# A graph convolution and mixture-of-experts kernel: routing chain, slot table and the first scatter-adds rewritten

## The diff under test

The exponential goes to a buffer of its own, so that the selection works on the logits less their maximum; the softmax sum and the weights come after the membership is handed to TensorE, whose counts are in bf16, with -1 for "row at or below" so that the scan's inclusive result needs no subtraction. The scan has zeros ahead of it in place of copies, the running sum over the experts takes three doubling steps, and the padding rows are masked once by a large negative number. The tile product of every chunk is on VectorE. The scatter-adds 1 to 3 take the same gate as the others; since a wait on zero isn't used, four scatter-adds with out-of-range indices raise each counter by 16 first. Left out of the diff are declarations, constants made on GpSimd and the same +16 in two waits of ScalarE.

```diff
--- before.py
+++ after.py
@@ -176,7 +176,13 @@
         DX = D + 4
         T8 = NT * NX
         XN = late(2 * CH * DX)
-        prob, sel1, sel2, sA, sB = [late(T8) for _ in range(5)]
+        PAD = 32 * NX
+        prob, sel1, sel2, expd = [late(T8) for _ in range(4)]
+        padded = [late(PAD + T8) for _ in range(2)]
+        pad_a, pad_b = [a[:, 0:PAD] for a in padded]
+        sA, sB = [a[:, PAD:PAD + T8] for a in padded]
+        ends = [late(2 * NX) for _ in range(2)]
+        member = prob[:, 0:-(-T8 // 2)].bitcast(BF16)[:, 0:T8]
         pos, texp_f, texp_i, tile_past = late(2 * NT), late(FT), late(FT, I32), late(FT)
...
                     first_weights(n)
                 for u in range(4):
-                    sp.wait_ge(added_out[u], 16 * len(range(u, FT, 4)))
+                    sp.wait_ge(added_out[u], 16 * len(range(u, FT, 4)) + 16)

...
@@ -627,15 +638,6 @@
                     chain(g.tensor_tensor(texp_f[:, :], texp_f[:, :], tile_past[:, :], ALU.add))
                 g.tensor_copy(texp_i[:, :], texp_f[:, :]).then_inc(b1_turned, 1)

-                for c in range(2 * NCH):
-                    if c % HOTS == 0:
-                        continue
-                    rows, at, node = hot_parts(c)
-                    pool.wait_ge(hot_at, c + 1)
-                    g.tensor_tensor(node[:, :, 1], at.rearrange("p n t -> p t n"),
-                                    tile_b[:, rows].unsqueeze(2).broadcast_to([P, CH, FT]), ALU.mult).then_inc(hot_tile, 1)
-
-
                 for n in range(2):
                     pool.wait_ge(xn_stored[n], 16 * SLOT_CH[n])
...
@@ -652,16 +654,20 @@
                 def scatter_add(n):
                     u = n % 4
                     pool.wait_ge(ys_ready, n + 1)
-                    if n >= 4:
+                    if n >= 1:
                         other = pool.value_load(gate_i[0:1, n:n + 1], min_val=0, max_val=16)
                     for earlier in range(max(0, n - 3), n):
-                        pool.wait_ge(added_out[earlier % 4], 16 if earlier < 4 else other + 16 * (earlier // 4))
-                    if n > 4:
+                        pool.wait_ge(added_out[earlier % 4], other + 16 * (earlier // 4) + 16)
+                    if n >= 1:
                         pool.sem_inc(may_add, 1)
                     pool.indirect_dma_start(out, bass.IndirectOffsetOnAxis(slot_i[:, n:n + 1], 0),
                                             ys[:, u * D:(u + 1) * D], None, bounds_check=N - 1, oob_is_err=False,
                                             compute_op=ALU.add).then_inc(added_out[u], 16)

+                for u in range(4):
+                    pool.indirect_dma_start(out, bass.IndirectOffsetOnAxis(no_row[:, 0:1], 0), zeros[:, :], None,
+                                            bounds_check=N - 1, oob_is_err=False,
+                                            compute_op=ALU.add).then_inc(added_out[u], 16)
                 pool.wait_ge(slots_set, 1)
                 for n in range(XLEAD):
...
                     if c + 2 < NCH:
                         norm_x(c + 2)
                 act.wait_ge(lmax_set, 1)
-                a.activation(prob[:, :], prob[:, :], ACT.Exp).then_inc(exp_done, 1)
+                a.activation(expd[:, :], prob[:, :], ACT.Exp).then_inc(exp_done, 1)
+                act.wait_ge(lmax_set, 2)
+                a.activation(second_exp[:, :], cw2[:, :], ACT.Exp).then_inc(exp_done, 1)


...
                 tt(by_tile(prob), bank(2, T8).rearrange("p (t e) -> p t e", e=NX), per_expert(gb), ALU.add)
                 chain(v.tensor_reduce(red[:, :], by_tile(prob), AX_X, ALU.max))
                 v.tensor_tensor(by_tile(prob), by_tile(prob), per_tile(red), ALU.subtract).then_inc(lmax_set, 1)
+                dve.wait_ge(lmax_set, 1)
+                by_choice = choice.rearrange("p (t k) -> p t k", k=4)
+                chain(v.scalar_tensor_tensor(out=by_tile(sA), in0=by_tile(prob), scalar=0.0, in1=per_expert(rank8),
+                                             op0=ALU.is_equal, op1=ALU.mult))
+                chain(v.tensor_reduce(red[:, :], by_tile(sA), AX_X, ALU.max))
+                v.tensor_scalar(by_choice[:, :, 1], red[:, :], -1.0, float(NX), ALU.mult, ALU.add)
+                tt(by_tile(sel1), by_tile(sA), per_tile(red), ALU.is_equal)
                 dve.wait_ge(exp_done, 1)
-                chain(v.tensor_reduce(red[:, :], by_tile(prob), AX_X, ALU.add))
+                chain(v.scalar_tensor_tensor(out=prob[:, :], in0=sel1[:, :], scalar=-3e38, in1=prob[:, :],
+                                             op0=ALU.mult, op1=ALU.add))
+                v.tensor_reduce(cw2[:, :], by_tile(prob), AX_X, ALU.max).then_inc(lmax_set, 1)
+                dve.wait_ge(lmax_set, 2)
+                tt(by_tile(sA), by_tile(prob), per_tile(cw2), ALU.is_equal)
+                tt(by_tile(sA), by_tile(sA), per_expert(rank8), ALU.mult)
+                chain(v.tensor_reduce(red[:, :], by_tile(sA), AX_X, ALU.max))
+                v.tensor_scalar(by_choice[:, :, 3], red[:, :], -1.0, float(NX), ALU.mult, ALU.add)
+                tt(by_tile(sel2), by_tile(sA), per_tile(red), ALU.is_equal)
+                tt(member, sel1[:, :], sel2[:, :], ALU.add)
+                v.scalar_tensor_tensor(out=member[:, T8 - NX:T8], in0=member[:, T8 - NX:T8], scalar=keep_row[:, 0:1],
+                                       in1=member[:, T8 - NX:T8], op0=ALU.mult, op1=ALU.mult).then_inc(member_set, 1)
+
+                v.memset(pad_a, 0.0)
+                v.memset(pad_b, 0.0)
+                v.memset(ends[0], 0.0)
+                v.memset(ends[1], 0.0)
+                chain(v.tensor_reduce(red[:, :], by_tile(expd), AX_X, ALU.add))
                 chain(v.reciprocal(cw1[:, :], red[:, :]))
-                tt(by_tile(prob), by_tile(prob), per_tile(cw1), ALU.mult)
-
-                for sel, cw in ((sel1, cw1), (sel2, cw2)):
-                    chain(v.tensor_reduce(cw[:, :], by_tile(prob), AX_X, ALU.max))
-                    tt(by_tile(sA), by_tile(prob), per_tile(cw), ALU.is_equal)
-                    tt(by_tile(sA), by_tile(sA), per_expert(rank8), ALU.mult)
-                    chain(v.tensor_reduce(red[:, :], by_tile(sA), AX_X, ALU.max))
-                    k = 0 if sel is sel1 else 2
-                    by_choice = choice.rearrange("p (t k) -> p t k", k=4)
-                    v.tensor_copy(by_choice[:, :, k], cw[:, :])
-                    v.tensor_scalar(by_choice[:, :, k + 1], red[:, :], -1.0, float(NX), ALU.mult, ALU.add)
-                    tt(by_tile(sel), by_tile(sA), per_tile(red), ALU.is_equal)
-                    if sel is sel1:
-                        chain(v.scalar_tensor_tensor(out=prob[:, :], in0=sel1[:, :], scalar=-2.0, in1=prob[:, :],
-                                                     op0=ALU.mult, op1=ALU.add))
+                v.tensor_copy(by_choice[:, :, 0], cw1[:, :])
+                dve.wait_ge(exp_done, 2)
+                v.tensor_tensor(by_choice[:, :, 2], second_exp[:, :], cw1[:, :], ALU.mult)
                 v.tensor_copy(dscr[:, :], zeros[:, 0:1]).then_inc(choice_set, 1)

-                chain(v.memset(valid[:, :], 1.0))
-                chain(v.tensor_scalar(valid[:, NT - 1:NT], not_pad[:, 0:1], 1.0, None, ALU.add))
-                tt(sA[:, :], sel1[:, :], sel2[:, :], ALU.add)
-                v.tensor_tensor(by_tile(prob), by_tile(sA), per_tile(valid), ALU.mult).then_inc(member_set, 1)
-
                 dve.wait_ge(rank_done, 1)
-                chain(v.tensor_copy(sA[:, :], bank(4, T8)))
-                now, then, shift = sA, sB, 1
+                chain(v.tensor_copy(padded[0][:, PAD:PAD + T8], bank(4, T8)))
+                now, then, shift = padded[0], padded[1], 1
                 while shift < NT:
-                    v.tensor_copy(then[:, 0:shift * NX], now[:, 0:shift * NX])
-                    tt(then[:, shift * NX:T8], now[:, shift * NX:T8], now[:, 0:T8 - shift * NX], ALU.add)
+                    tt(then[:, PAD:PAD + T8], now[:, PAD:PAD + T8], now[:, PAD - shift * NX:PAD + T8 - shift * NX], ALU.add)
                     now, then, shift = then, now, 2 * shift
-
-                chain(v.tensor_scalar(cap[:, :], now[:, T8 - NX:T8], float(P - 1), None, ALU.add))
-                chain(v.tensor_copy(cap_i[:, :], cap[:, :]))
+                now, then = now[:, PAD:PAD + T8], then[:, PAD:PAD + T8]
+
+                chain(v.tensor_scalar(cap_i[:, :], now[:, T8 - NX:T8], float(P - 1), None, ALU.add))
                 chain(v.tensor_scalar(cap_i[:, :], cap_i[:, :], -P, None, ALU.bitwise_and))
-                chain(v.tensor_copy(endx[:, :], cap_i[:, :]))
-                chain(v.tensor_copy(cap[:, :], endx[:, :]))
-                for e in range(1, NX):
-                    tt(endx[:, e:e + 1], endx[:, e - 1:e], cap[:, e:e + 1], ALU.add)
+                v.tensor_copy(cap[:, :], cap_i[:, :])
+                chain(v.tensor_copy(ends[0][:, NX:2 * NX], cap_i[:, :]))
```

(63 more changed lines are left out.)

## The computation

```python
# x (6250, 256); 100000 edges sorted by dst; D = 256, H = 512, 8 experts
x = x + gnn(layernorm(x), edges, edge_weight, ...)      # two graph convolutions, batch norm, relu
xf = layernorm(x)
probs = softmax(xf @ gate_w + gate_b)
top2_vals, top2_idx = top_k(probs, 2)
cw = zeros(N, 8); cw[row, top2_idx] += top2_vals        # weights as the softmax gives them
acc = 0
for e in range(8):                                      # float32 throughout
    h = gelu(xf @ W1[e] + b1[e])
    acc += cw[:, e:e+1] * (h @ W2[e] + b2[e])
out = x + acc
```

## Where the time went without the edit

| | |
|---|---|
| median of 3 runs | 2367.47 us (2364.4 to 2367.82) |
| profiled execution, its own time | 2368.72 us |
| its span | 2366.9 us |
| busy PE / DVE / ACT / POOL | 1929.2 / 933.9 / 424.3 / 1640.3 us |
| logits complete, VectorE starts on them | 1874.02 us |
| ScalarE's expert rows ahead of its first chunk product, end | 1901.18 us |
| last chunk of the slot table read | 1946.68 us |
| first gather starts | 1948.85 us |
| hidden layer of one tile at full clock (L1712) | 1.95 us |
| from tile to tile in the expert loop | 3.73 us |

### One profiled run, no edit

One profiled execution on the slowest core, in us unless ns is written; L12 is line 12 of the kernel. 1 busy time (PEld: TensorE's weight loads), 2 busy tenths in 40 slices (PEclk: granted clock), 3 DMA queues, 4 the chain that ended last, 5 costly groups with the idle time before them and its releaser, 6 DMA issues.

```text
span 2366.9 us, 30342 instructions
## 1 busy us (share of the span) xinstructions
PE 1929.2 (82%) x8788; PEld 1404.6 (59%) x8789; DVE 933.9 (39%) x2605; ACT 424.3 (18%) x1136; POOL 1640.3 (69%) x1654
## 2 busy tenths in 40 slices
PE   1044593999999998768999999999965639999997
PEld 1044352666566666545666666666644528999997
DVE  7999310222222235413233323323348763333332
ACT  1800100000000001100000000000025553444443
POOL 0777777777777777766777777777739255666665
PEclk7555796999999999968999999999985559999999
DMA  9994542666666645535666666665671236888895
GB/s 321 341 333 133 191 125 69 204 202 204 191 200 206 202 148 152 151 103 174 194 186 197 194 194 186 196 201 182 191 230 63 78 119 171 210 212 206 210 215 125
DMA packets 289125, 438.37 MB, mean 185 GB/s; under 512 B 41058, under 2 KB 224587, under 8 KB 288875
## 3 DMA queue, kind: packets, MB, share of 16 engines
q1 hardware_dynamic: 207979, 268.31, 35.1%
q0 software_dynamic: 79296, 166.47, 27.6%
q10 hardware_dynamic: 1728, 2.13, 0.3%
HBM read 341.71 MB, written 95.99 MB: 185 GB/s over the span
## 4 chain that ended last, share of the span: by engine, by line
POOL 54%; issue 18%; PE 17%; DVE 7%; DMA 2%; ACT 1%; SPq 0%; POOLq 0%; DVEq 0%; ACTq 0%
POOL arena L586 43%; POOL pair_weights L571 11%; PE psum L1712 7%; PE psum L1720 7%; PE psum L1703 1%; DMA out_dram<-ACC 1%; DVE edge_cols L1240 1%; DVE stats L1246 1%; DVE X L1243 1%; DMA rows_for_experts<-ACC 1%; DMA arena<-conv_rows,edge_cols 0%; PE psum L1661 0%; DVE ACC L1349 0%; DVE ACC L1235 0%; DVE ACC L954 0%
## 5 line engine op out<-in xcount | busy, mean ns | idle before, releaser
L586 POOL DMA_INDIRECT arena<-conv_rows,edge_cols x1064 | 1012.2, 951 | 339.9 <-issue 323.8
L1536 PE MATMUL psum<-arena,X 128*128 128x448 f32 x1960 | 820.5, 545 | 41.4 <-DMA arena<-pair_weights 28.5
L1586 PE MATMUL psum<-arena 128*128 128x256 f32 x2128 | 582.8, 393 | 96.2 <-DMA arena<-conv_rows,edge_cols 91.0
L1586 PEld LDWEIGHTS psum<-arena 128*128 128x128 f32 x2128 | 405.7, 196 | 310.4 <-issue 255.4
L1536 PEld LDWEIGHTS psum<-arena,X 128*128 128x128 f32 x1960 | 374.7, 192 | 267.3 <-issue 218.2
L1170 DVE TENSOR_TENSOR ACC<-ACC,psum 128x256 f32 x76 | 32.0, 422 | 897.4 <-PE psum L1554 897.4
L571 POOL DMA_INDIRECT pair_weights<-scale_b,mean_b x252 | 252.4, 1002 | 133.7 <-issue 76.5
L1149 DVE TENSOR_SCALAR arena<-iota,edge_cols 128x128 f32<-128x128 f32 x1064 | 281.0, 361 | 0.4 <-DVE ACC L1076 0.2
L661 POOL DMA_INDIRECT out_dram<-ACC x105 | 166.4, 1585 | 108.9 <-DMA out_dram<-ACC 77.5
L740 ACT ACTIVATE arena<-psum 128x256 f32<-128x256 f32 x76 | 29.0, 382 | 1021.6 <-PE psum L1586 1021.6
L1712 PE MATMUL psum<-ACC,arena 128*128 128x128 f32 x1680 | 208.4, 278 | 0.2 <-DVE ACC L1382 0.2
(11 more groups left out here) (301 smaller groups left out, 1398.3 us busy)
## 6 DMA issues: line engine op xcount, KB each, us to landing
arena<-pair_weights SPq DMA_DIRECT2D x469, 224.0 KB, 3.4
arena<-in_L_ffn_W_dram SPq DMA_DIRECT2D x113, 512.0 KB, 4.7
pair_weights<-zeros SPq DMA_DIRECT2D x5, 10976.0 KB, 73.2
arena<-conv_rows,edge_cols POOLq DMA_INDIRECT x1064, 2.9
conv_rows<-X SPq DMA_DIRECT2D x13, 896.0 KB, 5.9
X<-in_x_dram SPq DMA_DIRECT2D x12, 896.0 KB, 11.2
rows_for_experts<-ACC SPq DMA_DIRECT2D x7, 910.0 KB, 4.2
out_dram<-X SPq DMA_DIRECT2D x6, 896.0 KB
```

What stands on the lines that cost most here:

```text
L586: pool.indirect_dma_start(G[:, n * D:(n + 1) * D], None, y_tab[layer], bass.IndirectOffsetOnAxis(srcT[:, t:t + 1], 0)).then_inc(gathered[n ...
L1536: ins = m.matmul(bank(6 + c, BW), X[:, t * D + c * P:t * D + (c + 1) * P], table, start=(t == 0), stop=(t == NT - 1))
L1586: ins = m.matmul(bank(2 * (k % 2), D), S[:, n * P:(n + 1) * P], G[:, n * D:(n + 1) * D], start=(j == 0), stop=(j == GT - 1))
```

## A guess before measuring

Dependent steps from the last logit matmul to the first expert tile add directly to the end; TensorE bounds the expert loop behind. Gains 8 + 7 + 5.5 = 20.5 us, less about 1, give 19.5 us: 2348 us, range 2341 to 2356.

## On the chip

Change in run time: -0.33%.

| | before | after |
|---|---|---|
| median of 8 runs each | 2367.05 us | 2360.47 us |
| lowest to highest | 2364.4 to 2371.24 us | 2354.88 to 2363.68 us |
| profiled execution: its time, its span | 2368.72, 2366.9 us | 2363.68, 2361.9 us |

The ratio is 0.9967, interval 0.9958 to 0.9976: the kernel is faster by 6.6 us in the medians and by 7.8 us after this ratio. 2348 us was forecast, with a range to 2356.

The account below looks back on a forecast made before the run.

Parts of the forecast that it names:

- The step that failed: Last logit matmul to first expert tile: each step depends on the one before; the change acts there and on the loop's start.
- Routing: VectorE, 1874.02 to 1903.37: about seven full-size steps of 0.57 us and small steps go; 8 us, about 1 from bf16 matmuls.
- Slot table: First comparison to table read, 43.3 us: all products on VectorE, 14 chunks at 2.4 us, 36 us in all; gives 7 us.
- The late start: ScalarE's part of the slot table, as it writes expert rows until about 1901: costs about 1 us, three buffers covering most.
- First scatter-adds: Start of the expert loop: serial waits of the first four hold up gathers and idle TensorE 3.88 us; removal gives 5.5 us.
- The sum from the logits on: Routing, slot table and scatter-adds, 8 + 7 + 5.5 = 20.5 us, less about 1 us for ScalarE: 19.5 us.
- The rival that was named: Slot table: VectorE and GpSimd slow each other, 4 us a chunk instead of 2.4, table 22 us over forecast; 2370 us.

## Review

### Why the prediction was wrong

**The main cause.** The kernel was forecast at 2348 us and took 2360.47 against 2367.05 before, since one of its new constants, an int32 iota of one column that GpSimd makes at 1.77 us of the program, makes the 1,316 indirect DMAs of the pair weights and the convolutions slower: 967 instead of 958 ns and 953 instead of 946 ns (medians). With that iota alone added, the kernel before took 2381.7 us against 2367.74. With the new constants made only after the logits (and the tensors where they lay before), the kernel after took 2346.03 us against 2367.76.

**The step that failed** is the first one: that the change acts only between the last logit matmul and the start of the expert loop. The new constants (the iota, two memsets and a select in bf16, left out of the diff above) take less than 1 us together, ahead of a wait of 56 us. Their own time does cost nothing. But in the kernel before the chain of waits gave these indirect DMAs of GpSimd 54% of the span, and 1% of that is 13 us, two thirds of the forecast gain. The prediction named no cost at all ahead of the logits; they came 17.1 us later, at 1891.14 instead of 1874.02.

**Routing, forecast 8 us: right.** From 29.35 to 20.74 us, 8.6 us less. Six full-size steps (0.57 us), where seven were counted on, and the reciprocal left the chain or went under the counts on TensorE, and the running sum over the experts became three steps. The wait for the counts, now in bf16, went from 3.1 to 1.9 us, for which the forecast had about 1 us.

**Slot table, forecast 7 us less 1: right.** From 43.31 to 37.72 us. Nearly all of it was won at the start. In the kernel before, VectorE stood still for 8.73 us ahead of its fifth chunk, since GpSimd came to its products only at 1916.09. From the first comparison to that of the fifth chunk it was 15.99 us before and 10.97 after; from there to the read, 27.32 and 26.75. In steady work a chunk took about 2.5 us before as well, though VectorE had two operations for most chunks: beside GpSimd's product, its first comparison took up to 2.1 us instead of 0.6.

```profile
1919.36 0.60 DVE L1349 TENSOR_TENSOR ACC<-tmp,ACC 128x735 bf16<-128x735 bf16 x1 [8.73 <-PE psum L1686]
...
1922.68 2.08 POOL L635 TENSOR_TENSOR ACC<-ACC 128x735 bf16<-128x735 bf16 x1 [0.54 <-DVE ACC L1349]
1923.12 2.10 DVE L1349 TENSOR_TENSOR ACC<-tmp,ACC 128x735 bf16<-128x735 bf16 x1
```

In the kernel after, from the fourth chunk on, the chain of waits runs mostly through VectorE's three operations per chunk, 2.3 to 2.6 us each time. ScalarE starts its part late, 5.6 us behind the first comparison instead of 0.6, as it writes expert rows until 1917.62. These rows wait for DMAs that the shorter routing doesn't move: ScalarE ended them 27.2 us behind the logits before and 26.5 after, while the first comparison came at 20.7 instead of 29.4. The late start cost little, since three buffers go round: VectorE stood still for 1.59 us ahead of the fourth chunk and for 0.19 us ahead of the seventh.

**First scatter-adds, forecast 5.5 us: right in kind, 1.9 us short.** From the first gather to the end 7.4 us went. From the first to the last hidden layer it was 394.9 us before and 388.6 after, 6.3 us less, as TensorE idles no longer ahead of the tenth tile; 1.05 us more went behind the last hidden layer. By itself this part gives less, 2364.22 us against 2367.76: the dummy scatters then run too late, three of the four after the slot table is read, and put off the first gather by 3.7 us.

**The sum from the logits on** was forecast at 19.5 us and is 22.1 by the traces (492.9 to 470.8 us). The kernel with late constants, 2346.03 against 2367.76, is 21.7 us faster.

**The rival that was named**, VectorE and GpSimd slowing each other while the table is made (4 us a chunk instead of 2.4), did happen, but mostly on the harmless side. GpSimd's steps for the tile experts took 1978 ns (median) beside a working VectorE, against 552 before, and VectorE's product per chunk stayed at 1298 ns, against 1287. VectorE's second comparison grew from 0.69 to 0.86 us in five chunks, which took about 2.55 us each instead of 2.3, some 1.1 us in all. GpSimd had the time to lose: its last dummy scatter ended at 1949.13, and it then waited 2.1 us for VectorE until the first gather.

**What stays open.** The medians' 9 and 7 ns add up to 9.7 us of the 14 to 16 us that the iota costs. With the iota alone added, the logits came 15.0 us later, and the summed durations of these DMAs grew by 4.5 and 8.1 us: 12.6 us of it, 2.9 us more than the medians give, as some single DMAs took longer too. The rest was not traced. Some of the 17.1 us in the profiled pair may be chance: the stretch from the last gather to the logits took 137.3 us in the kernel after and 134.5 with the iota alone, and between 131.2 and 136.0 us in kernels whose gathers were all fast. Why an int32 iota changes the time of later DMAs isn't shown, nor why it leaves the 210 indirect DMAs of the expert loop as they were (982 ns a gather and 1584 ns a scatter-add with the iota alone added, 982 and 1585 without). It isn't the number of instructions (two more memsets: 2367.87 us against 2369.32), nor the bf16 constants (2368.44 against 2367.74), nor SBUF addresses (2369.35 against 2369.02). Whether it is the type, or one more iota at that place whatever its type, was not tried: the kernel before has six float32 iotas there, and none was added.

### What to carry to other kernels

Where a chain consists of a thousand equal instructions, compare their median and their summed duration in the two traces before anything else, also in parts that the diff doesn't touch: here 7 to 9 ns on each of 1,316 took back about half of a well-counted gain of 22 us. If such an engine also makes constants, make new ones behind its long stretch, or measure them alone. The four dummy scatters cost nothing only where their engine had time to wait; with such a helper operation, look at where it lands once the rest of the change is taken away.

### What the runs showed of the hardware that was not expected

- An int32 iota of 0.12 us on GpSimd ahead of its indirect DMAs: 953 instead of 946 ns per gather of 128 rows, 967 instead of 958 ns per scatter, in all four kernels that have it early and in none of the six that have it late or not at all. The indirect DMAs of the expert loop do not follow it: the gathers of the expert rows take 979 ns (median) in the kernel after with the iota early as with it late, and 982 ns in the kernel before with the early iota as without it; over all ten kernels they range from 979 to 987 ns, whatever the iota. The Trainium skill, "GPSIMD Engine Reference", section 2.1 "Instruction dispatch", says that GpSimd's cores take each instruction up in software, through a table of function pointers, as their code can be loaded at run time. No run here shows whether the shift comes from there.
- GpSimd beside VectorE: a tensor_scalar over 128 x 105 took 552 ns (median) in the kernel before, mostly with VectorE idle, and 1978 ns in the kernel after beside VectorE's bf16 comparisons and products, of which the second comparison grew from 0.69 to 0.86 us. Beside GpSimd's chunk products of 2.1 us in the kernel before, VectorE's first comparison took up to 2.1 us instead of 0.6. The Trainium skill, "GPSIMD Engine Reference", section 1 "Specifications", says that GpSimd's SBUF interfaces are shared with VectorE and that VectorE instructions with two SBUF inputs contend for them; the trace agrees, with 552 and 1978 ns on GpSimd.
- A scatter-add whose 128 indices all lie out of range still takes GpSimd 1.54 to 1.70 us where VectorE mostly rests, as long as a real one (1585 ns, median), and 1.88 to 2.23 us beside VectorE's table work.
